# One-core convolution plus low-rank FFN in split fp32: operand tiles placed alike modulo 512 bytes, and another head

## The edit

The operand tiles of TensorE (wt, yT, pb, u, xs, a, toep) come first in SBUF, ahead of the tiles whose size is no multiple of 512 bytes. The first step's convolution is done by four products of undifferenced blocks with two tap tables (twelve matmuls in place of nine), without `odd_ps`; the summed taps are formed once, later, for step 1. GpSimd loses the head's differences of step 0 and toep's low parts, and makes its low parts of W in two instructions each. W's parts 4 to 6 are queued ahead of x(1). `odd_ps` gets a whole PSUM bank. The orders of ScalarE, VectorE and TensorE in the head follow.

```diff
         wt_hi, wt_lo = (sb(f"wt_{h}", [P, KT, O], F32R) for h in ("hi", "lo"))
+        yT_hi, yT_lo = (sb(f"yT_{h}", [P, 2, KT, W2 * P], F32R) for h in ("hi", "lo"))
+        pb_hi, pb_lo = (sb(f"pb_{h}", [P, O], F32R) for h in ("hi", "lo"))
+        u_hi, u_lo = (sb(f"u_{h}", [P, W2 * P], F32R) for h in ("hi", "lo"))
+        xs_hi, xs_lo = (sb(f"xs_{h}", [P, 2, 3 * ODD], F32R) for h in ("hi", "lo"))
         a_hi, a_lo = (sb(f"a_{h}", [P, KT, ER], F32R) for h in ("hi", "lo"))
-        pb_hi, pb_lo = (sb(f"pb_{h}", [P, O], F32R) for h in ("hi", "lo"))
         toep_hi, toep_lo = (sb(f"toep_{h}", [P, G, 3, P], F32R) for h in ("hi", "lo"))
...
         x_in = sb("x_in", [P, 2, RAW])
         x_keep = sb("x_keep", [P, 2, W2, L])
-        xs_hi, xs_lo = (sb(f"xs_{h}", [P, 2, 3 * ODD], F32R) for h in ("hi", "lo"))
...
-        yT_hi, yT_lo = (sb(f"yT_{h}", [P, 2, KT, W2 * P], F32R) for h in ("hi", "lo"))
-        u_hi, u_lo = (sb(f"u_{h}", [P, W2 * P], F32R) for h in ("hi", "lo"))
...
-        stage = sb("stage", [P, 5, RAW])
+        stage = sb("stage", [P, 4, 2 * (EVEN + ODD)])
...
-        odd_ps = ctx.enter_context(nc.psum_tensor("odd_ps", [P, NB, I], F32))
+        odd_bank = ctx.enter_context(nc.psum_tensor("odd_ps", [P, 2, NB, I], F32))
+        odd_ps = odd_bank[:, 0, :, :]
...
+            for k in range(4, WCH - 1):
+                load_w(k)
             for g in range(2):
                 load_group(1, g)
-            for k in range(4, WCH - 1):
-                load_w(k)
-            sp.wait_ge(x_lo_ready, 3)
+            sp.wait_ge(x_lo_ready, G)
             sp.dma_start(a_nat, ffn_a).then_inc(a_loaded, 16)
...
+            def first_conv(g):
+                pe.wait_ge(toep_ready, g + 1)
+                pe.wait_ge(x_lo_ready, g + 1)
+                if g >= 2:
+                    pe.wait_ge(conv_biased, g - 1)
...
+                three(conv_ps[g % 2][:, 0, :, :],
+                      [(*t0, even_hi[:, :, 0:I], even_lo[:, :, 0:I]), (*t1, odd_hi, odd_lo)])
+                three(conv_ps[g % 2][:, 1, :, :],
+                      [(*t0, odd_hi, odd_lo), (*t1, even_hi[:, :, 1:], even_lo[:, :, 1:])]).then_inc(conv_done, 1)
...
+            def first_high(g):
+                act.wait_ge(first_x_loaded[g], 16)
...
+                copy(xs_hi[:, g % 2, 0:EVEN + ODD], raw(0, g)[:, 0:EVEN + ODD]).then_inc(x_hi_ready, 1)
+                act.wait_ge(toep_loaded[g], 16)
+                copy(toep_hi[:, g, 1:3, :], toep_nat[:, g, 1:3, :]).then_inc(toep_hi_ready, 1)
...
+            def first_low(g):
+                dve.wait_ge(x_hi_ready, g + 1)
+                rest(xs_lo[:, g % 2, 0:EVEN + ODD], raw(0, g)[:, 0:EVEN + ODD],
+                     xs_hi[:, g % 2, 0:EVEN + ODD]).then_inc(x_lo_ready, 1)
+                dve.wait_ge(toep_hi_ready, g + 1)
+                rest(toep_lo[:, g, 1:3, :], toep_nat[:, g, 1:3, :], toep_hi[:, g, 1:3, :]).then_inc(toep_ready, 1)
...
-            toep_low(0)
-            differ(0, 1)
-            toep_low(1)
             w_low(0)
-            differ(0, 2)
             w_low(1)
-            toep_low(2)
-            differ(0, 3)
-            toep_low(3)
             differ(1, 0)
             differ(1, 1)
             w_low(4)
```

More of the change, by code:

```diff
@@ L99, in build @@
             sem(s) for s in ("warm_set", "consts_set", "rows_summed", "rows_ready"))
-        toep_summed, toep_hi_ready, toep_ready, w_hi_ready, w_ready, w_pool_ready = (
-            sem(s) for s in ("toep_summed", "toep_hi_ready", "toep_ready", "w_hi_ready", "w_ready", "w_pool_ready"))
+        toep_summed, sum_hi_ready, sum_ready, toep_hi_ready, toep_ready = (
+            sem(s) for s in ("toep_summed", "sum_hi_ready", "sum_ready", "toep_hi_ready", "toep_ready"))
+        w_hi_ready, w_ready, w_pool_ready = (sem(s) for s in ("w_hi_ready", "w_ready", "w_pool_ready"))
         a_hi_ready, a_ready, pb_scaled, pb_hi_ready, pb_ready = (
@@ L106, in build @@
             sem(s) for s in ("odd_done", "conv_done", "u_done", "z_done", "m_done"))
-        first_differences, differences_ready, odd_biased = (
-            sem(s) for s in ("first_differences", "differences_ready", "odd_biased"))
+        differences_ready, odd_biased = sem("differences_ready"), sem("odd_biased")
         x_hi_ready, x_lo_ready, y_hi_ready, u_hi_ready, squared = (
@@ L134, in raw @@
         def raw(t, g):
-            return stage[:, 1 + g, :] if isinstance(t, int) and t == 0 and g >= 2 else x_in[:, g % 2, :]
+            if isinstance(t, int) and t == 0 and g >= 2:
+                return stage[:, 3, (g - 2) * (EVEN + ODD):(g - 1) * (EVEN + ODD)]
+            return x_in[:, g % 2, :]
         def windows(t, g):
@@ L152, in w_split @@
             if k in POOL_W:
-                return w_pool_ready, POOL_W.index(k) + 1
+                return w_pool_ready, 2 * POOL_W.index(k) + 2
             return w_ready, k - 1 if k < 4 else k - 3
@@ L160, in group_count, with odd_count @@
             return 4 * t + g + 1
+        def odd_count(t, g):
+            return 4 * t + g - 3
         @block.sync
@@ L200, in _ @@
                          ).then_inc(b_rows_loaded, 16)
+            for k in range(4, WCH - 1):
+                load_w(k)
             for g in range(2):
                 load_group(1, g)
-            for k in range(4, WCH - 1):
-                load_w(k)
-            sp.wait_ge(x_lo_ready, 3)
+            sp.wait_ge(x_lo_ready, G)
             sp.dma_start(a_nat, ffn_a).then_inc(a_loaded, 16)
-            sp.wait_ge(w_pool_ready, 1)
+            sp.wait_ge(w_pool_ready, 2)
             load_w(WCH - 1)
-            sp.wait_ge(w_pool_ready, 2)
+            sp.wait_ge(w_pool_ready, 4)
             sp.dma_start(b_nat, ffn_bm).then_inc(b_loaded, 16)
@@ L215, in _ @@
             sp.wait_ge(w_ready, 3)
-            sp.wait_ge(w_pool_ready, 4)
+            sp.wait_ge(w_pool_ready, 8)
             for t in range(2):
@@ L272, in conv @@
                 pe.wait_ge(x_lo_ready, group_count(t, g))
[L273 to L276, removed]
+                if not (isinstance(t, int) and (t, g) == (1, 0)):
+                    pe.wait_ge(odd_biased, odd_count(t, g) - 1)
+                pe.wait_ge(conv_biased, group_count(t, g) - 2)
                 for c, ps in enumerate((odd_ps, conv_ps[g % 2][:, 0, :, :], conv_ps[g % 2][:, 1, :, :])):
@@ L284, in conv @@
                 mm.then_inc(conv_done, 1)
+            def first_conv(g):
[3 more added lines that the diff above has]
+                    pe.wait_ge(conv_biased, g - 1)
+                even_hi, even_lo = (v[:, g % 2, 0:EVEN].rearrange("p (n i) -> p n i", n=NB) for v in (xs_hi, xs_lo))
+                odd_hi, odd_lo = (v[:, g % 2, EVEN:EVEN + ODD].rearrange("p (n i) -> p n i", n=NB)
+                                  for v in (xs_hi, xs_lo))
+                t0, t1 = ((toep_hi[:, g, c, :], toep_lo[:, g, c, :]) for c in (1, 2))
+                three(conv_ps[g % 2][:, 0, :, :],
+                      [(*t0, even_hi[:, :, 0:I], even_lo[:, :, 0:I]), (*t1, odd_hi, odd_lo)])
+                three(conv_ps[g % 2][:, 1, :, :],
+                      [(*t0, odd_hi, odd_lo), (*t1, even_hi[:, :, 1:], even_lo[:, :, 1:])]).then_inc(conv_done, 1)
             def u(f, par):
@@ L334, in _ @@
             keep_warm(m_ps[:, 1, :], WARM)
-            pe.wait_ge(toep_ready, 1)
-            conv(0, 0)
             pe.wait_ge(rows_loaded, 32)
@@ L340, in _ @@
             mm.then_inc(rows_summed, 1)
-            pe.wait_ge(toep_ready, 2)
-            conv(0, 1)
+            first_conv(0)
+            first_conv(1)
             for part in range(2):
@@ L345, in _ @@
             for g in range(2, G):
-                pe.wait_ge(toep_ready, g + 1)
-                conv(0, g)
+                first_conv(g)
                 first_z(0, 0, g)
-            conv(1, 0)
             first_z(1, 0, 0)
             first_z(1, 0, 1)
+            pe.wait_ge(sum_ready, 1)
+            conv(1, 0)
+            first_z(1, 0, 2)
             conv(1, 1)
-            first_z(1, 0, 2)
             first_z(1, 0, 3)
@@ L407, in x_high @@
             def x_high(t, g):
[L408 to L413, removed]
-                copy(xs_hi[:, g % 2, :], windows(t, g)).then_inc(x_hi_ready, 1)
-            def toep_high(g):
-                act.wait_ge(toep_summed, g + 1)
-                copy(toep_hi[:, g, :, :], toep_nat[:, g, :, :]).then_inc(toep_hi_ready, 1)
+                act.wait_ge(differences_ready, 2 * odd_count(t, g))
+                act.wait_ge(conv_done, group_count(t, g) - 2)
+                copy(xs_hi[:, g % 2, :], windows(t, g)).then_inc(x_hi_ready, 1)
+            def first_high(g):
+                act.wait_ge(first_x_loaded[g], 16)
+                if g >= 2:
+                    act.wait_ge(conv_done, g - 1)
+                copy(xs_hi[:, g % 2, 0:EVEN + ODD], raw(0, g)[:, 0:EVEN + ODD]).then_inc(x_hi_ready, 1)
+                act.wait_ge(toep_loaded[g], 16)
```

(66 more changed lines are left out.)

## The computation

```python
# x: 64 x 64 x 1024, cond: 64 x 128
def conv_part(x, c, weight, c_weight, bias):      # 4 groups, 9 taps, padding 4
    out = lax.conv_general_dilated(x, weight, (1,), [(4, 4)], feature_group_count=4, ...)
    return out + einsum('nd,od->no', c, c_weight)[:, :, None] + bias[None, :, None]

def ffn(y, W, b, A, B, p):                        # E, R = 8, 16; eight A's and B's as one rank of 128
    z = einsum('bsd,od->bso', y, W) + b
    u = einsum('bsd,edr->ebsr', y, A)
    m = einsum('ebsr,ero,e->bso', u, B, p)
    gamma = minimum(0.5 * norm(z) / (norm(m) + 1e-6), 1.0)
    return z + gamma * m

out = x + ffn(conv_part(x, ...), ...)
```

## Baseline

| | |
|---|---|
| time, median of 3 | 556.6 us (556.41 to 556.97) |
| profiled execution, its time | 556.98 us |
| profiled execution, its span | 555.1 us |
| mean granted TensorE clock | 0.978 of 2.4 GHz |
| PE / DVE / ACT / POOL busy, share of the span | 95% / 63% / 34% / 39% |

### Its profile

One profiled execution on the slowest core, in us unless ns is written; L12 is line 12 of the kernel. 1 busy time (PEld: TensorE's weight loads), 2 busy tenths in 40 slices (PEclk: granted clock), 3 DMA queues, 4 the chain that ended last, 5 costly groups with the idle time before them and its releaser, 6 DMA issues.

```text
span 555.1 us, 7949 instructions
## 1 busy us (share of the span) xinstructions
PE 529.0 (95%) x2742; PEld 446.7 (80%) x2742; DVE 349.6 (63%) x547; ACT 186.3 (34%) x291; POOL 215.0 (39%) x201
## 2 busy tenths in 40 slices
PE   7559799999999999999999999999999999999994
PEld 6448688888888888888888888888888888888883
DVE  4776847475774847577574747757474775858423
ACT  4334324242322424232242423324242332423211
POOL 5643344444243444324344442335444233533220
PEclk7598999999999999999999999999999999999998
DMA  8170524142231513223141322314132232321101
GB/s 282 62 284 21 207 77 157 35 153 77 95 114 56 170 35 135 76 95 126 48 167 48 123 76 96 131 57 152 57 114 76 104 124 70 138 84 55 69 17 60
DMA packets 21036, 57.21 MB, mean 103 GB/s; under 512 B 2464, under 2 KB 2976, under 8 KB 21024
## 3 DMA queue, kind: packets, MB, share of 16 engines
q1 hardware_dynamic: 21024, 57.06, 29.5%
HBM read 40.27 MB, written 16.78 MB: 103 GB/s over the span
## 4 chain that ended last, share of the span: by engine, by line
PE 86%; DVE 4%; issue 3%; POOL 2%; DMA 2%; ACT 1%; SPq 0%; DVEq 0%; POOLq 0%
PE z_ps L267 59%; PE side L267 8%; PE conv_ps L267 7%; PE m_ps L267 7%; PE odd_ps L267 4%; DMA stage<-in_a 1%; DVE yT_lo L525 1%; DVE y L542 1%; DVE yt L550 1%; DMA x_in<-in_xc 1%; DVE wt_lo L525 1%; ACT xs_hi L405 0%; POOL wt_lo L749 0%; POOL x_keep L755 0%; POOL x_keep L723 0%
## 5 line engine op out<-in xcount | busy, mean ns | idle before, releaser
L267 PE MATMUL z_ps<-wt_hi,yT_hi 128*128 128x512 f32 x512 | 204.2, 399 | 5.4 <-DVE yT_lo L525 5.4
L739 POOL TENSOR_TENSOR x_in<-x_in 128x256 f32<-128x256 f32 x122 | 100.1, 842 | 269.6 <-DMA x_in<-in_xc 269.6
L267 PE MATMUL z_ps<-wt_lo,yT_hi 128*128 128x512 f32 x512 | 204.1, 399 | 0.0
L267 PE MATMUL z_ps<-wt_hi,yT_lo 128*128 128x512 f32 x512 | 204.0, 398 | 0.0
L267 PEld LDWEIGHTS z_ps<-wt_hi,yT_hi 128*128 128x128 f32 x512 | 97.0, 189 | 25.7 <-issue 5.6
L267 PEld LDWEIGHTS z_ps<-wt_hi,yT_lo 128*128 128x128 f32 x512 | 97.1, 190 | 23.7
L267 PEld LDWEIGHTS z_ps<-wt_lo,yT_hi 128*128 128x128 f32 x512 | 97.1, 190 | 20.0
L405 ACT ACTIVATE xs_hi<-x_in 128x768 fp32r<-128x768 f32 x62 | 52.5, 846 | 165.0 <-PE conv_ps L267 155.4
L723 POOL TENSOR_TENSOR x_keep<-x_keep,zb 128x1024 f32<-128x1024 f32 x29 | 71.5, 2466 | 33.3 <-DVE zb L572 33.3
L405 ACT ACTIVATE yT_hi<-yt 128x512 fp32r<-128x512 f32 x64 | 40.5, 632 | 119.3 <-DVE yt L550 119.3
L525 DVE TENSOR_TENSOR xs_lo<-x_in,xs_hi 128x768 fp32r<-128x768 f32 x62 | 73.0, 1178 | 3.7 <-ACT xs_hi L405 3.6
(11 more groups left out here) (67 smaller groups left out, 622.9 us busy)
## 6 DMA issues: line engine op xcount, KB each, us to landing
x_keep<-in_x SPq DMA_DIRECT2D x32, 512.0 KB, 3.8
x_in<-in_xc SPq DMA_DIRECT2D x62, 258.0 KB, 2.9
out<-x_keep SPq DMA_DIRECT2D x31, 512.0 KB, 2.6
stage<-in_w SPq DMA_DIRECT2D x4, 512.0 KB, 6.6
x_keep<-in_w SPq DMA_DIRECT2D x4, 512.0 KB, 5.6
stage<-in_xc SPq DMA_DIRECT2D x2, 258.0 KB, 6.6
zb<-in_toep SPq DMA_DIRECT2D x4, 128.0 KB, 5.2
b_rows<-in_b SPq DMA_DIRECT2D x1, 512.0 KB, 7.9
```

What stands on the lines that cost most here:

```text
L267: mm = pe.matmul(ps, a, b, start=(first and i == 0 and k == 0), stop=(last and i == len(pairs) - 1 and k == 2))
L739: pool.tensor_tensor(differences(t, g, s), even_blocks(t, g)[:, :, s:s + I], odd_blocks(t, g), ALU.subtract).then_inc(differences_ready, 1)
```

## A guess before measuring

TensorE's pace was taken to bound the kernel from about 70 us, waits for operands before that. Terms: -4.5 (first z) - 4 (later waits) + 1 (added products) = -7.5 us, so 549.0 us, range 540.0 to 555.0.

## Timing with the edit

| | before | after |
|---|---|---|
| time, median of 4 | 556.5 us (556.16 to 556.97) | 542.97 us (542.92 to 543.71) |
| span of the profiled execution | 555.1 us | 541.6 us |
| mean granted TensorE clock | 0.978 | 0.984 |
| PE busy, share of the span | 95% | 97% |

What follows compares the result with a forecast made beforehand.

Steps and rivals of the forecast that it cites:

- The head: Before about 70 us: first z about 4.5 us earlier, later waits 4 us less, added products 1 us; sum -7.5 us.
- added products: In each conv(0): twelve products instead of nine cost 1.4 us, partly inside remaining waits, entered as +1 us.
- The pace: TensorE's products from about 70 us: 0.456 ns a column for both lengths, loss growing with columns; no change expected.
- The rival downwards: TensorE's products: if operands 32 bytes apart cause the 9% loss, some 40 us go, about 511 us; no own chance given.
- The later waits: In the head: 5.6 us in two waits hang on VectorE's order and A; W queued early takes 4 us away.
- GpSimd kept to W: In the head: with splitting x and toep without differences and sums, brings the first z about 4.5 us forward.
- The way to the slower side: In the head: ScalarE and VectorE become the limit, W's high parts come later; 558 us, slower given 0.11.

## Afterwards

### Why the prediction was right on the head and wrong on the pace

The change shortened the kernel from 556.5 to 542.97 us, and the gain has two causes of nearly equal size. TensorE's operand tiles lie elsewhere in SBUF, all at the same place modulo 512 bytes where some were 32 bytes off, and a loop step takes 31.78 us in place of 32.21; moving the tiles alone took the kernel to 551.32 us (ratio 0.9901, 0.9877 to 0.9925). And the head, the work before the loop, ends 7.1 us earlier, mostly because the first z (the product of y with W) starts 5.0 us earlier; the new head without the new places took 550.08 us (ratio 0.9875, 0.9854 to 0.9896).

- **The head: right as a sum, in part by luck.** It was put at 7.5 us and was 7.1. The first z was to start 4.5 us earlier and started 5.0 us earlier, at 14.20 us; of these, 3.75 us were there by the second transpose of y, ahead of the two yT_lo (the low parts of y) whose slowness the prediction had read. What followed was put at 3 us (4 us of later waits less 1 us of added products) and came to 2.1 us, by another way, as below.
- **The pace: wrong.** The failed step was "The loss grows with columns, not with weight loads, and wt doesn't move in the change. I therefore expect no change of pace". Before, products of 512 and 256 columns started 233 and 117 ns apart, 20 and 10 ns above columns divided by 2.4 GHz, the full clock. That both gave 0.456 ns a column was a coincidence of the old places: with all tiles alike the distances are 227 and 120 ns, an excess of 13 to 14 ns for either length. So the excess after the change goes with the product, and not with its columns. The prediction had itself said that no row had both operands at the same place, and then argued from the rows that there were; four kinds of product that all lie 32 bytes apart are one case seen four times. The missed term is 0.43 us a step: 108 long products that became 5.3 ns shorter, less 60 short ones that became 2.4 ns longer. So some 6 of the 13.5 us that the kernel gained came from a term that was put at nothing.
- **The rival downwards: right in its direction, wrong in its size.** It took all that the products' distances lay above columns divided by 2.4 GHz, some 9%, for the price of the 32 bytes, and came to 511 us. The new place took 5 of the 20 ns off the long products and added 2 to 3 ns to the short ones.
- **The later waits: the amount about right, the cause wrong.** The prediction took 4 us of two later waits away "with W queued early". Those waits did fall from 5.6 to 0.5 us. But with W's parts queued late again the kernel took 543.84 us (ratio 0.9747), no longer than the whole change, and the wait left in its trace, 2.1 us, ended within 0.3 us of the changed kernel's. By the traces the waits went because the splits of step 0 finish earlier, so that A's load, which waits for the last of them, is queued at 19.34 us and not at 31.27. Part of it came back as new waits: 2.8 us for a second yT_lo, and 2.5 us for pb_lo where it had been 1.3.
- **GpSimd kept to W: not needed as far as toep goes.** With toep's low parts back on GpSimd the first z started at 14.54 us, and the time was 544.48 us (ratio 0.9761). In the changed kernel GpSimd was idle until 10.6 us, but for four memsets at the start. What brings z forward is in the rest of the new head: the undifferenced convolution, the differences taken from GpSimd, the engines' orders, or W's low parts in two instructions. These weren't tried one by one, so that part of the cause stays open.
- **The way to the slower side: it didn't come.** In the first step ScalarE made the high parts of 516 columns of x and 256 of toep a group, in place of 768 and 384. VectorE took over toep's low parts, but its 516 + 256 columns a group stand against 768 of x alone before, when it also formed the sums of the taps. Over the head its busy time fell from 46.06 to 42.54 us, and ScalarE's from 29.36 to 28.61.

Why 32 bytes should matter stays open. Moving all tiles by 32 bytes together left the step at 31.78 us, so the place of one tile against another counts, not its own. The simple form of that, each product's own two operands, fell: with only a and toep moved off by 32 bytes the short products took 118 ns, but the last long product ahead of each conv group went from 227 to 235 ns, and the step became 31.82 us. The tile that is loaded next doesn't decide alone either, as the last z ahead of a conv group took 234 ns before the change, with wt and toep at the same place. That the 32 bytes, and not the new order of the tiles as such, set the pace of z is not shown: the old order with x_in rounded up to a multiple of 512 bytes wasn't run. Other distances than 0 and 32 bytes weren't tried.

### What to carry to other kernels

When TensorE is busy throughout, compare the distance between the starts of its products with columns divided by the clock, and look at where its operand tiles begin: 5 ns of 233 was 1% of this kernel, for a reordering of allocations. A tile whose size is no multiple of 512, here x_in with 8,224 bytes, moves every tile allocated behind it off that grid. And before arguing from a set of rows that something has no effect, look whether any of them has it varied: here all had the same 32 bytes.

### What the runs showed of the hardware

At the half clock (1.2 GHz) the distance of 512-column products was 427 ns, 512 / 1.2 to the nanosecond; from the changed kernel, at a granted clock of 0.50 from 30 to 32 us:

```profile
29.92 0.63 PE L274 MATMUL z_ps<-wt_hi,yT_hi 128*128 128x512 f32 x1
30.34 0.63 PE L274 MATMUL z_ps<-wt_lo,yT_hi 128*128 128x512 f32 x1
...
31.62 0.63 PE L274 MATMUL z_ps<-wt_lo,yT_hi 128*128 128x512 f32 x1
32.05 0.63 PE L274 MATMUL z_ps<-wt_hi,yT_lo 128*128 128x512 f32 x1
```

The fall to 1.2 GHz followed a wait of 2.8 us that ended at 28.30 us; with W's parts queued late the same wait, to 28.52 us, was followed by no fall (1.00 from 28 to 34 us). An excess over columns divided by the clock was seen only at 2.4 GHz. The Trainium skill, in "TensorE: Matmul & The Clock Gate", section "Wait — 56ns, not 53.3ns?", has the same for the half clock, and about 2.5 ns of fixed cost per product at the full one; the former agrees with these rows, while these fp32r products, each with its own weight load, paid 10 to 20 ns. The same page says in "Step-by-step: what each phase is for" that loading the next weights takes no read bandwidth from the running matmul. The last z ahead of a conv group went from 227 to 235 ns when only a and toep moved, so here the place of the tile that is loaded next does show in the running product's distance, and the measurement decides; whether read bandwidth is what it costs, no run here shows.

VectorE could be stretched while GpSimd split W. In the changed kernel a low part of toep took 1.51 us beside GpSimd's work and 0.41 us without it:

```profile
14.04 3.21 POOL L768 TENSOR_TENSOR wt_lo<-stage,wt_hi 128x512 fp32r<-128x512 f32 x2 [0.54 <-ACT wt_hi L423]
...
14.59 1.51 DVE L542 TENSOR_TENSOR toep_lo<-zb,toep_hi 128x256 fp32r<-128x256 f32 x1
...
18.86 0.41 DVE L542 TENSOR_TENSOR toep_lo<-zb,toep_hi 128x256 fp32r<-128x256 f32 x1
```

The Trainium skill, in "SBUF — State Buffer", section "SBUF: two separate sides", says that the two engines share a pair of SBUF ports which one instruction holds to its end while the other engine's blocks, also where a VectorE instruction has two SBUF inputs, as this one, and GpSimd's reads SBUF; the stretch from 0.41 to 1.51 us agrees with that.
